# A graph layer's prelude: smaller first chunks of x, six PSUM banks for the table, edge features on ScalarE's queue

### What does this kernel compute?

```python
ei = concatenate([x[src], edge_attr], -1)
core = maximum(ei @ W1 + b1, 0) @ W2 + b2
gate = sigmoid(ei @ Wg + bg)
agg = segment_sum(gate * core, dst, N)
out = layernorm(agg + x) * gamma + beta
return layernorm(x + out)          # no scale or shift
```

### Which lines change?

The first chunk of x has three tiles, the second four, the others seven; the first is loaded from ScalarE's queue and the second and third are issued ahead of the small loads, the third once the first buffer is free. The table's tiles go through six PSUM banks in place of two. Twenty matmuls on a constant tile, whose results nothing reads, take the place of the four that primed the banks. The weights are split by halves. The copy of `x` to `node_sum` goes out in seven parts during the first quads of the loop, each after a given quad's `h_ready`; the adds of windows start twelve quads later, catch up by doubled adds, and have six buffers in place of two. The loads of edge features are issued by ScalarE inside its cycle, in place of SyncE.

```diff
 XC = 7
-XCHUNKS = NT // XC
+XTILES = [(0, 3), (3, XC)] + [(t, t + XC) for t in range(XC, NT, XC)]
+TB = 6
+SUM_PARTS = -(-N // XN)
+WARM = 20
+NW = 6
+TURN = NW // 2
+OPEN = 4
+LATE = RING + 5 + (NW - 2) * QPG
...
+        ps_tab = [b[:, i, :] for b in (ps_hb, ps_gb, ps_cb) for i in range(2)]
...
-        win_sum = sb("win_sum", [P, 2, H])
+        win_sum = sb("win_sum", [P, NW, H])
...
+        def x_cols(c):
+            return min(N, XTILES[c][1] * P) - XTILES[c][0] * P
...
-            sp.dma_start(x_raw[:, 0], xT_v[:, :, 0:XN]).then_inc(x_loaded[0], 16)
-            sp.dma_start(x_raw[:, 1], xT_v[:, :, XN:2 * XN]).then_inc(x_loaded[1], 16)
+            def load_xT(c):
+                at, n = XTILES[c][0] * P, x_cols(c)
+                sp.dma_start(x_raw[:, c % 2, :, 0:n], xT_v[:, :, at:at + n]).then_inc(x_loaded[c % 2], 16)
+            load_xT(1)
+            sp.wait_ge(x_lo_done, 1)
+            load_xT(2)
...
-            sum_start(0)
...
             for t in range(NT):
-                c, tt = t // XC, t % XC
-                if tt == 2 and c + 2 < XCHUNKS:
-                    n = min(XN, N - (c + 2) * XN)
-                    sp.wait_ge(x_lo_done, c + 1)
-                    sp.dma_start(x_raw[:, c % 2, :, 0:n],
-                                 xT_v[:, :, (c + 2) * XN:(c + 2) * XN + n]).then_inc(x_loaded[c % 2], 16)
-                if tt == 5 and c + 1 < XCHUNKS:
-                    sum_start(c + 1)
+                for c in range(3, XCHUNKS):
+                    if t == max(1, XTILES[c - 2][1] - XC + 2):
+                        sp.wait_ge(x_lo_done, c - 1)
+                        load_xT(c)
...
+            for c in range(SUM_PARTS):
+                rows = slice(c * XN, min(N, (c + 1) * XN))
+                sp.wait_ge(h_ready, 1 + c * 5 // 2)
+                sp.dma_start(node_sum[rows, :], x[rows, :]).then_inc(node_sum_set, 16)
             more = passes(sp)
-            with sp.Fori(0, more + 1) as ps:
...
+            act.dma_start(x_raw[:, 0, :, 0:x_cols(0)], xT_v[:, :, 0:x_cols(0)]).then_inc(x_loaded[0], 16)
...
+            x_high(0)
             act.wait_ge(wtab_loaded, 16 * 2)
-            nc.scalar.activation(wtab_hi[:], wtab_raw[:], ACT.Copy).then_inc(w_hi_done, 1)
+            for k in range(2):
+                nc.scalar.activation(wtab_hi[:, k], wtab_raw[:, k], ACT.Copy).then_inc(w_hi_done, 1)
...
+            def load_ea(g, h, n=QPG):
+                for a in range(2):
+                    act.dma_start(ea_raw[a * DE:(a + 1) * DE, h, 0:n],
+                                  eaT[bass.ds(g * QPG, n), :, a * 2 * P:(a + 1) * 2 * P].rearrange(
+                                      "q d e -> d q e")).then_inc(ea_loaded[h], 16)
+            def load_next(ps, g, h, n=QPG):
+                act.wait_ge(ea_lo_done, ps * QUADS + (g - 1) * QPG)
+                load_ea(g, h, n)
...
+                if i % QPG == QPG - 1 and u < BLOCKS:
+                    rest = QUADS - (WINS - 1) * QPG
+                    load_next(ps, b * 2 + i // QPG + 2, i // QPG, rest if final and i == RING - 1 else QPG)
...
-            act.wait_ge(banks_primed, 1)
+            act.wait_ge(table_biased, NT)
...
-            pe.wait_ge(w_lo_done, 1)
-            for dst_bank in (ps_gb[:, 0, :], ps_gb[:, 1, :], ps_cb[:, 0, :], ps_cb[:, 1, :]):
-                mm = nc.tensor.matmul(dst_bank, wtab_hi[:, 0, 0:P], wtab_hi[:, 1, :], start=True, stop=True)
-            mm.then_inc(banks_primed, 1)
+            pe.wait_ge(consts_set, 2)
+            for _ in range(WARM):
+                nc.tensor.matmul(ps_misc[:, 0:P], ones[:], ones[:], start=True, stop=True)
...
-                if t >= 2:
-                    pe.wait_ge(table_biased, t - 1)
+                if t >= TB:
+                    pe.wait_ge(table_biased, t - TB + 1)
...
-            dve.wait_ge(w_hi_done, 1)
-            nc.vector.tensor_tensor(wtab_lo[:], wtab_raw[:], wtab_hi[:].bitcast(F32), ALU.subtract).then_inc(w_lo_done, 1)
             x_low(dve, nc.vector, 0)
+            for k in range(2):
+                dve.wait_ge(w_hi_done, k + 1)
+                nc.vector.tensor_tensor(wtab_lo[:, k], wtab_raw[:, k], wtab_hi[:, k].bitcast(F32), ALU.subtract).then_inc(w_lo_done, 1)
+            x_low(dve, nc.vector, 1)
...
-                    if o >= RING + 5 and (o - RING - 5) % QPG == 0:
-                        add_sum(ps, (o - RING - 5) // QPG)
+                    if o >= LATE and (o - LATE) % QPG == 0:
+                        for _ in range(1 + (o // QPG % 4 == 0)):
+                            if added <= (o - RING - 5) // QPG:
+                                add_sum(ps, added)
+                                added += 1
```

More of the change, by code:

```diff
@@ L47 @@
 XC = 7
-XCHUNKS = NT // XC
+XTILES = [(0, 3), (3, XC)] + [(t, t + XC) for t in range(XC, NT, XC)]
+XCHUNKS = len(XTILES)
 XN = XC * P
+TB = 6
[5 more added lines that the diff above has]
+LATE = RING + 5 + (NW - 2) * QPG
 NR = 3
@@ L57, in gnn_program @@
 def gnn_program(nc, xT, x, src_t, dst_t, dst, eaT, w1, b1, w2, b2, wg, bg, gamma, beta, ident_d, iota_d, out):
-    assert NT == XC * XCHUNKS and 0 < NREST <= P and QPG < TAIL < RING
+    assert NT % XC == 0 and 0 < NREST <= P and QPG < TAIL < RING and (BLOCKS - OPEN) % TURN == 0
     node_table = nc.dram_tensor("node_table", (N, 2 * H), F32).ap()
@@ L159, in gnn_program @@
         w_lo_done = sem("w_lo_done")
-        banks_primed = sem("banks_primed")
         stat_step = sem("stat_step")
@@ L232, in pass_start @@
             eng.wait_ge(pass_open, ps + 1)
+        def x_cols(c):
+            return min(N, XTILES[c][1] * P) - XTILES[c][0] * P
         def x_low(eng, nc_eng, c):
-            n = min(XN, N - c * XN)
+            n = x_cols(c)
             eng.wait_ge(x_hi_done, c + 1)
@@ L275, in _ @@
                 sp.dma_start(b2_b[:, t, :], b2[None, :].to_broadcast([P, H])).then_inc(consts_loaded, 16)
-            def sum_start(c):
-                rows = slice(c * XN, min(N, (c + 1) * XN))
-                sp.dma_start(node_sum[rows, :], x[rows, :]).then_inc(node_sum_set, 16)
-            sum_start(0)
             sp.wait_ge(consts_set, 1)
@@ L365, in _, with x_high @@
         def _(act):
+            act.dma_start(x_raw[:, 0, :, 0:x_cols(0)], xT_v[:, :, 0:x_cols(0)]).then_inc(x_loaded[0], 16)
             act.dma_start(bias_tab[:, 0:H], b1[None, :].to_broadcast([P, H])).then_inc(bias_loaded, 16)
             act.dma_start(bias_tab[:, H:], bg[None, :].to_broadcast([P, H])).then_inc(bias_loaded, 16)
-            act.wait_ge(wtab_loaded, 16 * 2)
-            nc.scalar.activation(wtab_hi[:], wtab_raw[:], ACT.Copy).then_inc(w_hi_done, 1)
-            for c in range(XCHUNKS):
-                n = min(XN, N - c * XN)
+            def x_high(c):
+                n = x_cols(c)
                 act.wait_ge(x_loaded[c % 2], 16 * (c // 2 + 1))
                 if c >= 2:
-                    act.wait_ge(table_mm, (c - 1) * XC)
+                    act.wait_ge(table_mm, XTILES[c - 2][1])
                 nc.scalar.activation(x_hi[:, c % 2, :, 0:n], x_raw[:, c % 2, :, 0:n], ACT.Copy).then_inc(x_hi_done, 1)
-                if c == 1:
+            x_high(0)
+            act.wait_ge(wtab_loaded, 16 * 2)
+            for k in range(2):
+                nc.scalar.activation(wtab_hi[:, k], wtab_raw[:, k], ACT.Copy).then_inc(w_hi_done, 1)
+            for c in range(1, XCHUNKS):
+                x_high(c)
+                if c == 2:
                     act.wait_ge(weights_loaded, 16 * W_LOADS)
@@ L403, in msg_high, with copy_sum, act_cycle @@
                 nc.scalar.activation(m_hi[:], msg[:], ACT.Copy).then_inc(mhi_done, 1)
-            def copy_sum(q, gc, h, first=False):
+            def copy_sum(q, gc, w, first=False):
                 act.wait_ge(seg_done, q + 1)
                 if not first:
-                    act.wait_ge(sum_added, (gc - 1) * 16)
-                nc.scalar.activation(win_sum[:, h], ps_sum, ACT.Copy).then_inc(sum_copied, 1)
-            def act_cycle(ps, b, i, n=2 * RING, last=False):
+                    act.wait_ge(sum_added, (gc - (NW - 1)) * 16)
+                nc.scalar.activation(win_sum[:, w], ps_sum, ACT.Copy).then_inc(sum_copied, 1)
+            def load_ea(g, h, n=QPG):
[6 more added lines that the diff above has]
+                load_ea(g, h, n)
+            def act_cycle(ps, b, i, u, n=NW * QPG + RING, final=False, last=False):
                 q = ps * QUADS + (b * RING + i)
@@ L423, in act_cycle @@
                 if n >= RING - 1 and i % QPG == QPG - 1:
-                    copy_sum(q - QPG, ps * WINS + (b * 2 + i // QPG - 1), (i // QPG + 1) % 2, first=n < RING + QPG)
+                    copy_sum(q - QPG, ps * WINS + (b * 2 + i // QPG - 1), (2 * u + i // QPG - 1) % NW, first=n < NW * QPG + QPG)
                 if n >= 2:
@@ L442, in _ @@
                 pass_start(act, ps)
+                for h in range(2):
+                    load_ea(h, h)
                 seed_gate(ps, 0, 0)
-                for n in range(2 * RING):
```

(71 more changed lines are left out.)

### Where does the old version spend its time?

The page is one execution under the profiler, slowest core; times in us unless marked ns, Lnnn a source line. Parts: engine busy times, 40 slices in busy tenths (PEclk is TensorE's granted clock), DMA queues, the critical chain, the costliest instruction groups (busy, mean ns, idle before and its releaser), DMA issues.

```text
span 1524.6 us, 37139 instructions
## 1 busy us (share of the span) xinstructions
PE 1381.8 (91%) x13612; PEld 1321.3 (87%) x13612; DVE 1140.1 (75%) x1600; ACT 1130.2 (74%) x1256; POOL 1109.9 (73%) x946
## 2 busy tenths in 40 slices
PE   6959999999999999999999999999999999999100
PEld 4749999999999999999999999999999999999100
DVE  4536777777777777777777777777777777777697
ACT  2117878888888888788888888887888888887366
POOL 1337777777777777777777777777777777775464
PEclk9979999999999999999999999999999999999655
DMA  9977777777777777777777777777777777776362
GB/s 287 348 222 214 194 196 195 196 195 196 195 195 197 196 195 196 199 195 196 196 193 199 196 196 195 197 195 196 195 196 195 193 195 193 195 197 200 100 217 113
DMA packets 125190, 303.43 MB, mean 199 GB/s; under 512 B 18924, under 2 KB 57286, under 8 KB 125045
## 3 DMA queue, kind: packets, MB, share of 16 engines
q0 software_dynamic: 76640, 227.34, 57.1%
q1 hardware_dynamic: 48229, 75.48, 16.4%
q10 hardware_dynamic: 288, 0.26, 0.2%
HBM read 274.48 MB, written 34.93 MB: 203 GB/s over the span
## 4 chain that ended last, share of the span: by engine, by line
PE 89%; DVE 6%; DMA 3%; ACT 1%; issue 0%; POOL 0%; SPq 0%; ACTq 0%; POOLq 0%; DVEq 0%
PE ps_cb L557 39%; PE ps_sb L571 15%; PE ps_hb L537 12%; PE ps_gb L546 10%; PE ps_hb L522 9%; PE ps_hb L509 4%; DVE n_bn L755 2%; DVE n_nm L783 2%; DMA node_table<-n_sum 1%; DVE n_sum L793 1%; DMA x_raw<-in_xT 1%; DMA node_sum<-win_sum,sum_idx 0%; DVE n_mv L765 0%; ACT n_sum L474 0%; DMA gat<-node_table,src_idx 0%
## 5 line engine op out<-in xcount | busy, mean ns | idle before, releaser
L817 POOL DMA_INDIRECT gat<-node_table,src_idx x832 | 912.4, 1097 | 273.9 <-issue 256.8
L557 PE MATMUL ps_cb<-w_hi,h_hi 128*128 128x256 f32 x1664 | 470.4, 283 | 1.5 <-ACT ps_cb L396 1.4
L557 PE MATMUL ps_cb<-w_hi,h_lo 128*128 128x256 f32 x1664 | 469.2, 282 | 0.0
L557 PE MATMUL ps_cb<-w_lo,h_hi 128*128 128x256 f32 x1664 | 469.1, 282 | 0.0
L693 DVE SCALAR_TENSOR_TENSOR h_lo<-ps_hb,h_hi 128x1024 fp32r<-128x1024 f32 x208 | 254.7, 1224 | 180.5 <-ACT h_hi L422 180.5
L396 ACT ACTIVATE ps_cb<-b_b 128x1024 f32<-128x1024 f32 x208 | 214.1, 1030 | 200.7 <-DVE msg L663 200.7
L663 DVE TENSOR_TENSOR msg<-ps_cb,gate 128x1024 f32<-128x1024 f32 x208 | 254.8, 1225 | 104.0 <-PE ps_cb L557 103.9
L557 PEld LDWEIGHTS ps_cb<-w_hi,h_hi 128*128 128x128 f32 x1664 | 314.5, 189 | 2.2 <-ACT ps_cb L396 1.9
L557 PEld LDWEIGHTS ps_cb<-w_lo,h_hi 128*128 128x128 f32 x1664 | 314.6, 189 | 0.0
L557 PEld LDWEIGHTS ps_cb<-w_hi,h_lo 128*128 128x128 f32 x1664 | 314.2, 189 | 0.0
L667 DVE TENSOR_TENSOR m_lo<-msg,m_hi 128x1024 fp32r<-128x1024 f32 x208 | 254.8, 1225 | 24.6 <-ACT m_hi L403 24.4
(11 more groups left out here) (73 smaller groups left out, 2026.2 us busy)
## 6 DMA issues: line engine op xcount, KB each, us to landing
ea_raw<-in_eaT SPq DMA_DIRECT2D x138, 192.0 KB
gat<-node_table,src_idx POOLq DMA_INDIRECT x832, 3.6
node_table<-n_sum SPq DMA_DIRECT2D x48, 256.0 KB, 6.8
n_x<-in_x SPq DMA_DIRECT2D x16, 384.0 KB, 4.3
n_sum<-node_sum SPq DMA_DIRECT2D x16, 384.0 KB, 3.6
out<-n_sum SPq DMA_DIRECT2D x16, 384.0 KB, 2.5
x_raw<-in_xT SPq DMA_DIRECT2D x6, 896.0 KB, 9.9
node_sum<-in_x SPq DMA_DIRECT2D x6, 896.0 KB
```

The lines of the kernel that those rows point to most:

```text
L557: mm = nc.tensor.matmul(ps_c[:, t, :], a[:, p, t // 2, c, (t % 2) * P:(t % 2 + 1) * P], b[:, c, :], start=False, stop=(t % 2 == 1 and n == ...
L817: nc.gpsimd.indirect_dma_start(gat[:, i, t, :], None, node_table, bass.IndirectOffsetOnAxis(ap=src_idx[:, col:col + 1], axis=0)).then_inc( ...
```

### What were the times without the change?

| | before |
|---|---|
| time, median of 3 | 1527.16 us (1524.59 to 1529.95) |
| time of the profiled execution | 1527.02 us |
| span of the profiled execution | 1524.6 us |
| PE, PEld, DVE, ACT, POOL busy | 91%, 87%, 75%, 74%, 73% |
| q0 (gathers and adds), share of 16 DMA engines | 57.1%, 227.34 MB |
| q1 (all other loads and stores) | 16.4%, 75.48 MB |

### What was expected?

The prediction took a chain through the node-feature table to set the time before the loop, and TensorE inside it. Gains of 5 + 3 - 1 + 2 = 9 to 10 us gave 1517.5 us, between 1509 and 1524.

### What happened to the run time?

The kernel needs nearly the same time, 0.36% more.

| | before | after |
|---|---|---|
| time, median | 1526.49 us (6 runs) | 1533.31 us (6 runs, 1528.97 to 1536.41) |
| ratio to before | | 1.0036, 95% interval 1.0021 to 1.0051 |
| profiled execution: time, span | 1527.02, 1524.6 us | 1528.97, 1526.7 us |

The change made the kernel slower by 0.36%. The profiled execution after is the shortest of the six, 4.3 us under their median, so its trace shows less of the loss than a usual one has.

What follows compares the result with a forecast made beforehand.

Steps and rivals of the forecast that it cites:

- Inside the loop TensorE is busy all the time, so nothing can be gained there.: Loop: TensorE is always busy, so the change gains nothing there; no gain or loss was counted for it.
- The last store should take 3 us less: End of the prelude: without the copies of x beside it, the last table store gets 3 us shorter.
- Moving the copies out of the prelude: Prelude and loop: 3 us gained on the last store; the seven copies among the gathers may cost 1 us.
- The early start of the table: Prelude: first chunk and weights ready by about 8 us, but tiles 14 to 20 only near 37; most is lost.
- The table's own term: Prelude: from the fourth chunk on, 35 tiles of 1.4 us end near 86 us, a gain of 5 us.
- The loads on ScalarE's queue: Loop: two 0.6 us issues take 1.4 us against 1.07 us of waiting; the 0.33 us left should vanish.
- Its strongest way to be slower: Loop: the 0.33 us doesn't vanish; 69 pairs cost 23 us, making about 1540 us; no chance was given.
- The cold stretch: A shorter cold stretch of TensorE, with other transfer stalls that go, gives back some 2 us.

### Why was the prediction wrong?

The forecast was 1517.5 us, 9 to 10 us faster, against a measured 1533.3, 6.8 us slower. About half of the miss lies in the loop, which the forecast took as untouched, and this half turned a gain into a loss. The other half lies in the terms of the prelude and the first quads: by quad 5 the changed kernel was 3.4 us ahead, where the forecast had 9 to 10.

**The main cause: catch-up adds in pairs.** Because the copies of x to `node_sum` went into the loop, the adds of window sums start twelve quads late, and four times two are issued back to back. The second waits for the first to land (2.9 to 4.7 us), and GpSimd issues no gather meanwhile. Its lead over TensorE, from a quad's last gather issue to that quad's first activation (`h_hi`), was 14 us before and fell to 5.6 us at quads 51 and 63, and TensorE lost 5.8 us between quads 50 and 65 of the shortest execution. Of these, 3.7 us were idle time; of the rest, part went at a lower granted clock behind the waits (0.66 at 510 to 515 us, 42 matmuls in place of 55). With the extra adds one quad later, and nothing else altered, the kernel took 1524.3 us, a ratio of 0.9987 against 1.0036: the pairing costs 0.49%, or 7.5 us, more than the whole slowdown. With the copies back before the loop and the pairs kept the ratio was 1.0057; with the adds on their old schedule as well, 1.0005. With all adds in pairs the kernel took 1603 us.

**The step that failed: "Inside the loop TensorE is busy all the time, so nothing can be gained there."** The sentence is right for gains and says nothing of losses: the forecast priced the seven copies at 1 us and left the new schedule of adds without a term. Measured for that schedule: 7.5 us. What hid it was GpSimd's busy share of 79% there (394.49 of 500 us). From the page before:

```profile
L817 POOL DMA_INDIRECT gat<-node_table,src_idx x832 | 912.4, 1097 | 273.9 <-issue 256.8
```

Each gather issue has 0.30 us of its own gap before it, put down to "issue"; twelve gathers of 1.10 + 0.30 us and one add of 1.62 + 0.30 us make 18.7 us, and three quads of TensorE 18.8 us. By this sum GpSimd was nearly full. But the sum does not settle it, for the durations are not fixed: six in ten gathers take under 1.0 us and one in twelve about 1.9, and in the changed kernel, with shorter gathers (1.05 us) and longer adds (2.14 us), the sum comes to 18.6 us again, though the lead is 4 us shorter. With all gathers at 0.95 us it would be 16.9. What stretches them isn't shown. What is shown is how slowly a lead comes back: from 11.9 to 16.9 us in the 11 quads after the first pair, from 10.4 to 12.9 in the 11 after the second, 0.45 and 0.23 us a quad.

**"The last store should take 3 us less": the second step that failed.** It took 7.66 us, before 7.35. The forecast put its time down to the copies beside it, but without them it was as long. It is slow by its shape, 106 rows: the store of 128 rows before it landed in 2.0 us, and split into 96 and 10 rows the last part landed in 1.79 us and the kernel took 1519.5 us (ratio 0.9956), from 1524.3 (0.9987).

**Moving the copies out of the prelude: nearly right in sum, by luck.** The forecast gave it 3 us, on the last store, against 1 us of cost. Measured between kernels with and without the move: 2.8 to 5.2 us at the loop's start, by a fourth chunk of x that is issued and ready earlier and not by the store; and 2 us of cost in the first five quads. Net, 1524.3 us against 1526.7. The cost was mainly one stall: right behind the second copy an issue of edge features held ScalarE's queue for 3.80 us (median 0.61), and quad 3 came 8.36 us after quad 2 in place of 5.76 before. Two issues together took 2.46 to 4.44 us at this place in the three kernels with the copies in the loop, and 1.27 to 1.56 us in the three with the loads on the same queue and the copies before it.

**The early start of the table is nearly lost to the fourth chunk.** The forecast said so: issue at 24 us, a landing of 7 us, ready near 37, table done near 86. Measured: issue at 20.5, a landing of 10.05 us, ready at 36.4, table done at 87.6. So the time of readiness was right by luck, by two misses of 3 us that cancel. By the last store the gain was 3.3 us, not 5. The table's own term lacks the clock: TensorE, ahead by then, idled for 7.78 us, its granted clock stood at 0.50 when it took up tile 14 (the first of the fourth chunk), and the next nine matmuls took 1.8 us more than at 0.23 us each. And tile 14 started at 41.15 us in the kernel before, not near 41.6.

**The loads on ScalarE's queue.** The forecast held: two issues of 0.6 us vanish in the wait for VectorE and what slack TensorE's order leaves. With them and the old adds, 200 quads took 1251.33 us, before 1251.34. Its strongest way to be slower, 23 us from these loads, was the wrong suspect.

**The cold stretch.** Some 2 us were forecast together with other stalls. Measured 2.8 us: the first `core` block (the multiplication by `W2`) took 3.10 us, at the granted clock of 1.00 (110 to 125 us), in place of 5.24 at 0.73, so quad 2 came 5.49 us after quad 1, not 8.31. This differs between executions: with the extra adds one quad apart the block took 3.79 us, and with the last store split as well 4.12.

Left open: the other five executions were 0.7 to 7.4 us longer than the profiled one. That a lead near its lower end makes the loop touchy would fit, but none of them has a trace.

### What carries over to other kernels?

An engine that is 79% busy and feeds the bottleneck through a ring may have little room: add to each instruction the gap that always stands before it, and compare the sum per round with the bottleneck's round. Such a sum can come out full because durations stretch, so look also at how fast the engine's lead comes back after a stall. Then follow the lead along the loop, and price every new wait on it against that lead, the waits of a catch-up above all; an ordered pair of read-modify-write transfers is best issued with other work between its two halves. A transfer at a serial point, here the last store before the gathers, is worth reading by itself: its row count can decide it, whatever else the queues carry. And work that starts early but then has to wait may give back part of its gain in a lower clock.

### What did the runs show of the hardware?

- A store of 106 rows of 2 KB took 7.35 to 7.72 us in every kernel that had it; in the changed kernel 128 rows landed in 2.0 us right before it (DMA view, 84 to 86 us: issues, KB each, median us to landing). While little but the store of 106 rows was under way (88.4 to 90.0 us), the DMA engines' mean share was 0.10 and 0.16, or 1.6 and 2.6 of 16:

```profile
node_table<-n_sum SPq DMA_DIRECT2D x2, 256.0 KB, 2.0
...
88.40:89.20 0.80, 0.00 (x0) 0.00 (x0) 0.13 (x1) 0.00 (x0) 0.00 (x0) 1.00 0.10 36
89.20:90.00 0.80, 0.00 (x0) 0.00 (x0) 0.80 (x1) 0.00 (x0) 0.00 (x0) 1.00 0.16 38
```

  The Trainium skill, "DMA: Bandwidth & Descriptors", in the section "Why a DMA increments its semaphore by 16 and not by 1", states that a transfer runs on the largest number of engines up to 16 that divides the outermost dimension (the slowest that is not 1) of both its source and its destination. An estimate by this rule: 2 engines for 106 rows, 16 for 96 and 10 for 10. The share above and the 1.79 us after the split agree.
- TensorE's granted clock stood at 0.50 (1.2 of 2.4 GHz) at 36 to 40 us, after 7.78 us without a matmul, and matmuls of 128x512 then started 0.43 us apart; after a wait of 2.51 us, at the clock of 1.00, they started 0.23 us apart.
- GpSimd regained a lost lead only in part: it was 10 us after a pair at quad 39, 13 by quad 50; and after the last pair it stayed at 8 to 10 us for 140 quads, while the kernels without pairs ran at 13 to 18 us. What holds it at either level wasn't tried.
- An add into HBM rows that waited for the one before it went 2.9 to 4.7 us after the end of that one's issue, in the loop.
- Issuing a load of 192 KB takes 0.6 us of the issuing engine's queue. Beside 896 KB copies within HBM it took 3.80 us once, in which ScalarE did nothing else, and 2.56 us in another kernel.
